# A message-passing kernel on one core: the next one-hot built ahead of split and join, the prologue and the first step's tail reordered, degrees taken from ScalarE's second pick pass

**Trace summary.** One profiled execution on the slowest core, in us unless ns is written; L12 is line 12 of the kernel. 1 busy time (PEld: TensorE's weight loads), 2 busy tenths in 40 slices (PEclk: granted clock), 3 DMA queues, 4 the chain that ended last, 5 costly groups with the idle time before them and its releaser, 6 DMA issues.

```text
span 1008.0 us, 25699 instructions
## 1 busy us (share of the span) xinstructions
PE 916.1 (91%) x6730; PEld 708.4 (70%) x6730; DVE 568.5 (56%) x1279; ACT 437.7 (43%) x786; POOL 705.8 (70%) x755
## 2 busy tenths in 40 slices
PE   4399999999999999999997999999999999999997
PEld 4377767767767767767774677777777777777775
DVE  6366556556556556556553554656565555556553
ACT  5544434435435435435432344444444454444432
POOL 6677776776776776776733777777777777777773
PEclk9779999999999999999997998999999999999998
DMA  5534444434434434434422444444444444444431
GB/s 161 149 96 109 114 105 106 109 101 105 109 101 104 108 102 105 107 102 103 108 73 55 110 107 105 111 110 113 107 110 109 111 109 106 112 110 112 109 106 49
DMA packets 118485, 106.76 MB, mean 106 GB/s; under 512 B 53655, under 2 KB 86813, under 8 KB 118461
## 3 DMA queue, kind: packets, MB, share of 16 engines
q1 hardware_dynamic: 82204, 52.68, 20.0%
q0 software_dynamic: 23360, 47.89, 19.6%
q10 hardware_dynamic: 12896, 5.90, 2.0%
HBM read 98.18 MB, written 8.19 MB: 106 GB/s over the span
## 4 chain that ended last, share of the span: by engine, by line
PE 45%; DMA 28%; DVE 8%; issue 7%; POOL 7%; ACT 2%; DVEq 1%; SPq 0%; POOLq 0%; ACTq 0%
PE bank L598 23%; DMA gath<-p_tab,src_idx 20%; PE bank L588 8%; PE bank L618 7%; DMA src_idx<-src_groups 7%; POOL gath L338 6%; DVE src_onehot L817 2%; PE bank L624 2%; PE bank L641 2%; PE bank L642 2%; DVE gath L824 1%; DVE act_in L847 1%; DVE rest L798 1%; PE bank L534 1%; DVE p_parts L800 1%
## 5 line engine op out<-in xcount | busy, mean ns | idle before, releaser
L338 POOL DMA_INDIRECT gath<-p_tab,src_idx x730 | 689.6, 945 | 282.1 <-issue 192.9
L598 PE MATMUL bank<-p_parts,src_onehot 128*128 128x384 bf16 x1275 | 230.1, 332 | 35.5 <-DVE src_onehot L817 31.9
L447 ACT ACTIVATE act_in<-act_in 128x512 f32<-128x512 f32 x208 | 129.9, 625 | 284.1 <-DVE act_in L847 276.9
L588 PEld LDWEIGHTS bank<-rhs,lhs 97*128 97x128 f32 x1664 | 217.4, 195 | 30.8 <-ACT fetch_ids L499 11.0
L588 PE MATMUL bank<-rhs,lhs 97*128 97x128 f32 x1664 | 224.0, 278 | 16.4 <-ACT fetch_ids L499 10.8
L847 DVE TENSOR_TENSOR act_in<-bank,gath 128x512 f32<-128x512 f32 x208 | 142.4, 685 | 157.6 <-DMA gath<-p_tab,src_idx 113.3
L598 PE MATMUL bank<-p_parts,hT 128*128 128x384 bf16 x1275 | 229.5, 331 | 0.5 <-DVE gath L824 0.4
L618 PE MATMUL bank<-onehot,act_in 128*128 128x64 f32 x1664 | 210.7, 270 | 5.2 <-issue 4.0
L618 PEld LDWEIGHTS bank<-onehot,act_in 128*128 128x128 f32 x1664 | 204.3, 193 | 5.6 <-issue 5.6
L598 PEld LDWEIGHTS bank<-p_parts,src_onehot 128*128 128x128 bf16 x1275 | 120.7, 100 | 116.8 <-issue 41.6
L440 ACT ACTIVATE lhs<-dst_rows,window_neg 64x512 f32<-64x512 int32 x208 | 147.2, 708 | 68.4 <-DVE tile_out L890 64.3
(11 more groups left out here) (87 smaller groups left out, 305.9 us busy)
## 6 DMA issues: line engine op xcount, KB each, us to landing
dst_rows<-dst_row SPq DMA_DIRECT2D x208, 128.0 KB
lhs<-edge_t SPq DMA_DIRECT2D x208, 64.0 KB
gath<-p_tab,src_idx POOLq DMA_INDIRECT x730
rhs<-q_tab SPq DMA_DIRECT2D x208, 32.0 KB
src_idx<-src_groups SPq DMA_DIRECT2D x208, 2.0 KB
p_tab<-base_tab SPq DMA_DIRECT2D x6, 256.0 KB, 2.2
q_tab<-base_tab SPq DMA_DIRECT2D x6, 256.0 KB, 2.2
p_tab<-tile_out ACTq DMA_DIRECT2D x23, 64.0 KB
```

Source lines behind the costliest of these rows:

```text
L338: nc.gpsimd.indirect_dma_start(gath[:, u, j, :], None, p_tab[s], bass.IndirectOffsetOnAxis(ap=src_idx[:, u, j:j + 1], axis=0)).then_inc(ga ...
L447: nc.scalar.activation(act_in[:, u, :, :], act_in[:, u, :, :], ACT.Relu).then_inc(relu_done, 1)
L588: last = nc.tensor.matmul(bank[PRE_BANK[u]][:, j * C:(j + 1) * C], lhs[:, u, j * P:(j + 1) * P], rhs[:, u, :], start=True, stop=True)
L598: last = nc.tensor.matmul(fetched, src_onehots[u // SPREAD][:, t, :], p_parts[s][:, t, :, :].rearrange("p k c -> p (k c)"), start=(t == 0) ...
```

**Old kernel.**

- time, median of 3 runs: 1009.57 us (1009.1 to 1009.64)
- the profiled execution: 1009.95 us, of which its span (first to last instruction) is 1008.0 us
- mean granted TensorE clock: 0.967 of full speed
- PE busy: 916.1 us, 91% of the span
- POOL busy: 705.8 us, 70%
- DVE busy: 568.5 us, 56%
- ACT busy: 437.7 us, 43%
- start of step 0's second iteration on PE: 60.7 us
- end of step 0 (last messages added): 533.6 us
- first gather of step 1: 541.7 us

**Computes.**

```python
h = jnp.maximum(_layernorm(x, axis=-1), 0.0)
for _ in range(2):
    edge_input = jnp.concatenate([h[ei], h[ej], edge_attr], axis=-1)   # ei = src, ej = dst
    m_ij = jax.nn.relu(edge_input @ We1 + be1) @ We2 + be2
    m = jax.ops.segment_sum(m_ij, ej, num_segments=N)
    h = h + m
out = x + h + bias
```

**Modification.**

- **One-hot first.** At u = 3 DVE runs `build_src_onehot(s, i + 1, 0)`, then `split_tiles`, then `join_rows`; before it was join, split, one-hot.
- **Degrees by ScalarE.** In step 0 the second pick pass (the Relu, L443) also writes the sum along its free dimension, which is the number of the group's edges at each of the window's 64 nodes, to `deg_cols[:, u]`. PE turns this column into a row by one fp32 matmul with the identity (64 partitions in, 1 x 64 out) in place of the four bf16 matmuls of L624. The Relu pass gets a wait until the group four earlier has been summed.
- **Prologue.** ACT no longer clears `msgT` (DVE does so, first of all); its first activation is a square root of one column (`root_warm`), so that the root's table is loaded at once. The transposition and folding of `We2` move from the middle of the batches to behind the main flag. The loads of `w2` and `be2` go from ACT's queue to SP's. POOL makes `node_ids` before the norm instead of after it, and the ones row of `lhs` after it. `deg_one` is set after four of the seven P parts instead of after all.
- **Tail of step 0.** PE computes the P half of the two last tiles first (four matmuls 128 wide, into bank 6), then the Q half (into bank 7, the bank of the fetches); DVE adds each half for itself (256 wide); ACT sends P as soon as it is there. PE's first fetch of step 1 waits for the Q half to be read.

VectorE, step 0's last iteration (written out, outside the loop), from the sum's one-hot at u = 3: before (`gath<-bank` is the join, `rest` and `p_parts` the split, `src_onehot<-bank,node_ids` the next one-hot) and now.

Two DMAs, one table load and the clearing of `msgT` no longer stand ahead of the first root. The diff's core:

```diff
@@ pool
-            nc.gpsimd.memset(lhs[WINDOW + CE:K_PRE, :, :], 1.0).then_inc(bias_ready, 1)
+            nc.gpsimd.iota(node_ids[:, :, :], ...).then_inc(ids_ready, 1)
...
-            nc.gpsimd.iota(node_ids[:, :, :], ...).then_inc(ids_ready, 1)
+            pool.wait_ge(pool_norm_done, sum(dve_share(n) < n for _, n in BATCHES))
+            nc.gpsimd.memset(lhs[WINDOW + CE:K_PRE, :, :], 1.0).then_inc(bias_ready, 1)
@@ act
-            clear_messages(msgT[:, :])
+            nc.scalar.activation(root_warm[:, :], eps[:, :], ACT.Sqrt)
...
-                nc.scalar.activation(picks, picks, ACT.Relu, bias=1.0, scale=-1.0).then_inc(picks_built, 1)
+                if s == 0 and not first:
+                    act.wait_ge(msgs_summed, done - U + 1)
+                nc.scalar.activation(picks, picks, ACT.Relu, bias=1.0, scale=-1.0,
+                                     accum_out=deg_cols[:, u:u + 1] if s == 0 else None).then_inc(picks_built, 1)
...
                 act.wait_ge(p_staged, len(BATCHES))
-                for t0, n in BATCHES:
+                copy_turned()
+                for t0, n in BATCHES[:4]:
                     part_first(t0, n)
                 set_degrees()
+                for t0, n in BATCHES[4:]:
+                    part_first(t0, n)
+                copy_folded()
@@ pe, sum_messages
-                    for j in range(TILES):
-
-                        half = onehot[:, u, j, :].bitcast(bf16).rearrange("p (n two) -> p n two", two=2)[:, :, 1]
-                        last = nc.tensor.matmul(m[0:1, WINDOW:2 * WINDOW],
-                                                ones[:, :].bitcast(bf16)[:, 1:2], half,
-                                                start=(j == 0), stop=(j == TILES - 1))
+                    last = nc.tensor.matmul(m[0:1, WINDOW:2 * WINDOW], deg_cols[:, u:u + 1], ident[0:WINDOW, 0:WINDOW],
+                                            start=True, stop=True)
@@ pe, update_tiles
+                if n > 1 and s < STEPS - 1:
+                    for k, into, done in ((0, bank[6], tail_p_prod), (1, bank[7], tile_prod)):
+                        for j in range(n):
+                            nodes = slice((t + j) * P, (t + j + 1) * P)
+                            o = into[:, j * C:(j + 1) * C]
+                            nc.tensor.matmul(o, msgT[:, nodes], w21[:, k * C:(k + 1) * C], start=True, stop=False)
+                            last = nc.tensor.matmul(o, deg_one[0:1, nodes], be21[:, k * C:(k + 1) * C], start=False, stop=True)
+                        last.then_inc(done, 1)
+                    return
@@ dve
+            nc.vector.memset(msgT[:, :], 0.0).then_inc(msg_zero, 1)
             tile_stats(0, *BATCHES[0])
...
+                    if u == U - 1 and not (last and s == STEPS - 1):
+                        build_src_onehot(s, i + 1, 0)
+                    if u == U - 1 and tile and not first_tile and s < STEPS - 1:
+                        split_tiles(s, i - LAG - 1)
                     if u in PE_GROUPS and not opening:
                         join_rows(s, i, PE_GROUPS.index(u))
-                    if u == U - 1 and tile and not first_tile and s < STEPS - 1:
-                        split_tiles(s, i - LAG - 1)
-                    if u == U - 1 and not (last and s == STEPS - 1):
-                        build_src_onehot(s, i + 1, 0)
```

More of the change, by code:

```diff
@@ L68, in gnn_kernel @@
         eps = sb("eps", [P, 1])
+        root_warm = sb("root_warm", [P, 1])
         window_ids = sb("window_ids", [P, WINDOW])
@@ L423, in _, with copy_turned, copy_folded @@
             nc.scalar.activation(window_ids_ps, window_ids[:, :], ACT.Copy).then_inc(ids_placed, 1)
-            act.wait_ge(weights_in, 16 * W_DMAS)
-            nc.scalar.activation(tail_rows[0:1, :], tail_rows[0:1, :], ACT.Copy, scale=2.0).then_inc(fold_ready, 1)
+            def copy_turned():
+                act.wait_ge(w2_turned, 1)
+                nc.scalar.activation(w2T[:, :], bank[6][:, 0:C], ACT.Copy).then_inc(w2T_ready, 1)
+                act.wait_ge(weights_in, 16 * W_DMAS)
+                nc.scalar.activation(tail_rows[0:1, :], tail_rows[0:1, :], ACT.Copy, scale=2.0).then_inc(fold_ready, 1)
+            def copy_folded():
+                act.wait_ge(folded, 1)
+                nc.scalar.activation(w21[:, :], bank[6][:, 2 * C:4 * C], ACT.Copy).then_inc(fold_ready, 1)
+                nc.scalar.activation(be21[:, :], bank[6][0:1, 0:2 * C], ACT.Copy).then_inc(fold_ready, 1)
             def set_degrees():
@@ L468, in send_tiles @@
                                              ).then_inc(first_parts, 1)
+                    if n > 1:
+                        act.wait_ge(tile_staged, s * TURNS + t + 1)
+                    act.dma_start(q_tab[s + 1][rows, :].rearrange("(t p) c -> p t c", t=n), tile[:, 0:n, 1, :]
+                                  ).then_inc(q_stored[s + 1], 16)
                 else:
@@ L655, in windowed_iteration @@
                         pe.wait_ge(src_onehot_ready, U * (s * ITERS + i) + U)
+                        if first and s == 0:
+                            pe.wait_ge(fetch_ids_ready, 1)
                         spread_ids(i + 1)
@@ L713, in _ @@
                     pe.wait_ge(msgs_added, (s + 1) * GROUPS)
+                    pe.wait_ge(rows_joined, FETCHES * (s + 1) * ITERS)
                     update_tiles(s, LOOP_TILES, False, TAIL_TILES)
             with pe.Else():
+                fold_w2()
+                pe.wait_ge(fold_ready, 3)
                 for s in range(STEPS):
@@ L871, in finish_tiles @@
                 tile = tile_out if n == 1 else tail_out
+                if s < STEPS - 1 and n > 1:
+                    for k, made, source, done in ((0, (tail_p_prod, s + 1), bank[6], tail_p_staged),
+                                                  (1, (tile_prod, s * TURNS + t + 1), bank[7], tile_staged)):
+                        dve.wait_ge(*made)
+                        nc.vector.tensor_tensor(tile[:, 0:n, k, :], source[:, 0:n * C].rearrange("p (t c) -> p t c", t=n),
+                                                base_tab[:, bass.ds(t, n), k, :], ALU.add).then_inc(done, 1)
+                    return
                 if s < STEPS - 1:
```

47 lines of the change are left out of this document (19 added, 28 removed).

**Predicted.** PE, waiting for VectorE's one-hot, was taken to bound step 0, and POOL's gathers step 1. Terms 23.7 + 5.7 + 5.5 + 3.4 = 38.3 off the profiled 1009.95 gave 971.65, as a median 971.3 us; range 963 to 981.

**Outcome.** New time over old: 0.9666, so faster.

| | before | changed |
|---|---|---|
| median of 4 runs each | 1009.40 us | 975.84 us (974.42 to 976.44) |
| ratio, with its interval | | 0.9666 [0.9649, 0.9682] |
| profiled execution | 1009.95 us | 974.42 us (span 972.5) |
| forecast | | 971.3 us, range 963 to 981 |

The changed kernel is 33.6 us faster; 38.3 were forecast.

The account below looks back on a forecast made before the run.

Parts of the forecast that it names:

- first rival: Step 0's degree matmul is no cheaper than the four: term 0 to -2.6, total 977.0 to 979.6 us; chance 0.20.
- One-hot ahead: Step 0, DVE at u = 3: one-hot built before split and join removes all 21 PE waits, 23.7 us.
- the rival that takes half back: Step 0: PE waits for the joined rows instead, half of 23.7 us comes back, 983 us; chance 0.10.
- The room of 0.2 us: Step 0, DVE at u = 3: one-hot and split end about 223.2, the join can start at 223.35.
- Degrees: Step 0 on PE: one fp32 matmul for four bf16 saves 0.055 us in each of 104 groups, 5.7 us.
- Prologue: Before the main part: earlier root, clearing and check_edges, and degrees set earlier bring DVE's entry 5.5 us forward, 3.5 to 7.5.
- the 1.3 us that hung on it in the sum: Prologue, check_edges: term 1.2 if POOL's memset can hold DVE; 2.5 without that, the sum 1.3 lower.
- Tail: End of step 0: 1.5 us less wait before PE's last sum, P leaves 1.9 earlier; together 3.4 us.
- Step 1: Step 1 is POOL's pace and its own tail: gain 0, 466.3 us from first gather to end.
- The floor: Step 0: POOL's gathers at 1.248 us allow no PE saving below 963.0 us; as a rival, 963.0 to 967, chance 0.13.
- The slower rival: Step 0: ACT's summing, waiting pick pass makes ACT a bound, 1025 us at 3.0 us more a group; chance 0.02.
- I get at most about 1.8 us, against two groups: Step 0, ACT: the added wait's hold on the Relu pass and relu, against two groups until PE wants either.

Follow-up runs that it names:

- the order alone: Kernel before with only VectorE's order at u = 3 changed to one-hot, split, join: 984.83 us, ratio 0.974.
- doubled matmul: Changed kernel with the fp32 degree matmul issued twice in place: 989.92 us, ratio 0.9795.
- the turned column: Changed kernel with the degree column turned by TensorE's transpose instead of the fp32 matmul with the identity: 970.78 us, ratio 0.9608.

**Why the prediction was right, and where it missed.**

The measured 975.84 lies in the range, but between two of the outcomes that were named: just above the forecast's 968 to 975 and below the first rival's 977.0 to 979.6.

**One-hot ahead (23.7 forecast; by the timelines 25.0 alone, 27.1 taken back).** Right in mechanism, a little small. The 21 waits were 1.13 us each, and with the order alone each of the 21 iterations fell by 1.19 us. Where the other 0.06 comes from is not known. No PE wait appears in place of the old one, and the split ends just ahead of the join as laid out, so the rival that takes half back fell. The room of 0.2 us that the prediction saw was 0.04.

**Degrees (5.7 forecast; about 1 by the timeline, nothing measurable in the whole time).** This is the step that failed: "I take 0.155" for the new matmul, which measured 0.20. The 0.155 was a middle between 0.235 and the 0.105 that came from "at the 0.0525 us of a removed record": the earlier trace rows gave 0.21 us for four records, and I divided it by four, as if it were all stream. It is not. PE's fetch of 12 x 384 bf16 columns, 202.90 to 204.86, runs at 4608 / 1.96 = 2351 columns a microsecond. Four bf16 matmuls of 64 columns are 256 columns, an estimated 0.11 us; that leaves 0.10 of the 0.21 that the stream does not explain. The doubled matmul costs 0.11 more as well, so the fp32 matmul streams as long as the four did by this estimate, and 0.09 are left over in its 0.20 as well: a part that is paid once, whether one matmul stands there or two. The 0.055 a group that I forecast needs one record less, and the turned column shows just that, 0.05.

The Trainium skill (FP8 and Floating Point Precision, TensorE Precision Notes) has true fp32 take four passes. By it 64 fp32 columns are 256 column passes, an estimate of 0.11 us at 2351 columns a microsecond; the trace agrees with 0.11 for the second matmul. The first rival was this rule, with term 0, and for this term it was the right one. My argument against it, that the weights are one column and not 128, does tell against the 0.235 of the message sum's fp32 matmuls, where the weight loads are nearly as long as the matmuls (83.9 us of PEld beside 86.6 of PE, 100 to 480 us). It doesn't tell against a matmul as dear as the four. The kernel came out under that rival's 977.0 to 979.6 by the other terms.

**Prologue (5.5 forecast, 5.5 measured in the profiled pair).** DVE's entry went from 43.03 to 37.55, forecast 37.5; the first reciprocal from 9.83 to 6.17, forecast near 6.4. That it meets the forecast to 0.1 is luck: with the old prologue the order alone enters at 42.55, and nine executions with the new one lie between 37.44 and 38.32, 37.78 on average, so that 5.0 is the better figure. The experiments bound the root's part by 2.6 and 3.6 where 3.4 stood. The memset does hold DVE: `window_neg` ended at 19.21, the memset at 19.14, and alone it takes 0.26. The Trainium skill (SBUF — State Buffer, Who interferes with whom) has an exclusive lock between VectorE and GpSimd: where a `tensor_scalar` runs in a mode that uses both ports, whoever issues first holds the shared pair for the whole instruction. The trace agrees with that, as the memset started at 17.34 and `window_neg` at 17.43; which mode `window_neg` ran in no run here shows. Of the 1.3 us that hung on it in the sum, 0.3 to 0.7 reached DVE's entry.

**Tail (3.4 forecast).** The P half brought 1.9, as forecast, and 2.0 when taken back. The wait did not bring its 1.5. From the degree matmul two groups ahead of the last to the first product it was 6.62 us before (526.99 to 533.61) and 6.20 after (494.48 to 500.68). DVE's chain was shorter, but PE's last sum took 1.94 us instead of 1.21, because the clock had fallen by the end of the wait ahead of it (granted clock 0.50 from 497.9 to 500.3, 1.00 from 493 to 496). In the second profiled execution of the changed kernel the clock was still 1.00 from 499.8 to 501.0, and the same stretch took 5.23:

```profile
496.40 0.27 PE L632 MATMUL bank<-ident,deg_cols 64*1 64x64 f32 x2
...
499.82 1.08 PE L629 MATMUL bank<-onehot,act_in 128*128 128x64 f32 x8 [1.89 <-issue]
...
501.63 0.80 PE L647 MATMUL bank<-w,msgT 128*128 128x128 f32 x2 [0.53 <-DVE msgT L885]
```

So the term is 0.4 or 1.4, by which way the clock goes. In the other kernels with this order and tail the last sum takes anything from 1.08 to 1.94 us.

**Step 1 (0 forecast, -0.7 measured).** From its first gather to the end of the span it took 465.7 us, forecast 466.3.

**The sum.** Of the 35.5 us, 25.0 are the order and 0.8 the degrees (the 21 iterations, 396.3, 371.3 and 370.5), 0.4 the tail's wait, 1.9 the P half, 5.5 the prologue and 0.7 step 1. The last 1.2 lie between DVE's entry and the fifth turn, 83.6 us before and 82.4 after, and most of them are chance: the second iteration on PE took 18.83 us before, 17.78 in this execution of the changed kernel and 19.36 in its second, where the granted clock from 56 to 62 us was 0.60 and not 0.90. The forecast had 4.9 too much for the degrees and 1.1 for the tail's wait, 1.3 too little for the order, 0.7 for step 1 and these 1.2; that is 2.8 us net, 971.65 for a profiled 974.42. The median lies another 1.4 higher, about what the clock's rise alone can move. So the near hit is in part luck, as other terms made up for half of the miss.

**The floor (963.0 forecast).** Without the degree matmul the kernel is held at 966.75, with POOL at its own pace. Of the missing 3.8 us, 3.0 lie ahead of the tail's first product, which came at 491.9 where the floor had 488.9. POOL kept its pace: its last gather of step 0 ended at 484.6, and the floor had 484.3. But from there to the product it took 7.3 us, where the floor had the 4.6 of step 1's tail.

**The slower rival.** It had the right engine and the wrong way. The sum itself was cheap: by groups of instructions of the changed kernel, 100 to 480 us, ACT's accumulated pass costs one more instruction,

```profile
L447 ACT ACTIVATE lhs<-lhs 64x512 f32<-64x512 f32 x86 | 54.2, 630 | 54.5 <-PE bank L632 51.2 <-issue 1.9
...
L447 ACT ACTIVATION_READ_ACCUMULATOR lhs<-lhs 64x1 f32 x85 | 15.9, 187 | 0.0
```

0.187 us a group, and the added wait holds ACT for 51 us in all without PE once waiting. But the prediction asked for 2.4 us more work on ACT in a group before it counts. Yet one group less of slack in the wait costs 92 us, through the copy queued behind it and PE's clock. "I get at most about 1.8 us, against two groups" was near for the wait as written (42 times in 380 us, 2.3 at the longest) and gave no warning of how near the edge lay. The kernel whose degrees were taken back has no such wait and is no faster, so the wait as written costs nothing that can be measured.

Not tried: one column of degrees for each group, which would need no added wait.

**What to carry to other kernels.**

When the bound engine waits for a helper once in a loop, look in the helper's queue for what stands ahead of the awaited work and could stand behind it; here moving three blocks of code was some 25 of 34 us. Price a small matmul as a fixed part plus its columns (four times over for fp32, as the doubled matmul shows) at the pace of a long stream of the same trace, and never divide a group's time by its records. Look at its weight load too: the message sum's fp32 matmuls, with 128 columns of weights, take 0.235 us each and not 0.11. A wait added in an in-order queue is priced by what stands behind it: make it one step stricter once, and see how near the cliff is.

**What the runs showed that I had not expected.**

- A wait of 1.8 to 1.9 us in an otherwise unbroken stream can cost PE half its clock for what follows: the last sum of step 0 took 1.94 us in one execution and 1.08 in another after the same wait of 1.89, and the kernel with the stricter wait lost its clock behind both of its waits shown above. Such a wait can cost twice what the waits view says: 4.1 us an iteration there for 1.8 us of waiting and a slower stretch behind it.
- Turning a column by a transpose is one record where the fp32 matmul with the identity is two, and 5 to 6 us of this kernel.
- A sum asked of ACT is an instruction of its own, 0.187 us for 64 rows.
- Two executions of the same kernel differ by 1.6 us in one iteration, the one in which PE's granted clock rises from its lower level to its upper. Every other steady iteration of step 0 agrees to 0.01 us, so a term of 1 us is better read from iterations than from medians.
